# Placing the segments of a selective scan between those of a transformer stage: by even time, or by a table of room

### What does this kernel compute?

```python
h = tok(x)                         # windowed attention, 12 heads, queries pooled 2:1 -> (16, 128, 192)
h = h + linear_attn(norm(h))       # random features, M = 64; output projection; layer norm
h = h + moe(norm(h))               # top-1 of 3 experts, 192 -> 768 -> 192, gelu
h = h + selective_scan(norm(h))    # delta, B, C from x;  h_t = a_t * h_(t-1) + b_t;  y = sum_n h_n * c_n,  N = 16 states
h = h + mlp(norm(h))               # 192 -> 128 -> 192 -> 192, layer norm
```

### What does the change do?

A second table, M_ROOM, holds a number for each of the middle's 34 segments. In the fifth stage alone a scan segment's place is no longer taken as a share of the middle's time. It is taken as a share of the sum of M_ROOM, and the place is put where the middle, measured by M_TIMES, has used up that much room. The middle's places, and all other stages, are as before. No instruction is added or dropped; the order in which each engine meets those of the two threads is another.

```diff
+        M_ROOM = ([3, 2.5, 2.5, 0.6, 0.8, 0.6, 0.3, 0.3, 0.3, 1, 1, 1, 1, 1, 1.5]
+                  + [2, 1.5, 2, 1.3, 2.5, 2.5, 1.3, 3, 1.5, 3, 0.5, 0.5, 0.5, 0.5, 2.5, 3, 3, 1.5, 5])
...
+        def in_room(x):
+
+            left = x * sum(M_ROOM)
+            for k, room in enumerate(M_ROOM):
+                if left <= room or k + 1 == len(M_ROOM):
+                    return (sum(M_TIMES[:k]) + M_TIMES[k] * left / room) / sum(M_TIMES)
+                left -= room
...
-                order = sorted((a + (z - a) * sum(times[:k]) / sum(times), t, k) for t, (_, times, (a, z)) in enumerate(threads)
+                def place(t, times, a, z, k):
+                    x = a + (z - a) * sum(times[:k]) / sum(times)
+                    return in_room(x) if s == G and t == 1 else x
+
+                order = sorted((place(t, times, a, z, k), t, k) for t, (_, times, (a, z)) in enumerate(threads)
                                for k in range(len(times)))
```

### What did one profiled run look like?

How to read it: one execution, slowest core, us unless ns; L and a number is a source line. 1 busy time by engine, 2 the same in 40 slices (tenths; PEclk the granted TensorE clock), 3 DMA queues, 4 the chain that set the end, 5 groups by cost and what they waited for, 6 DMA issues and landing times.

```text
span 862.2 us, 12957 instructions
## 1 busy us (share of the span) xinstructions
PE 698.8 (81%) x4626; PEld 480.7 (56%) x4626; DVE 616.2 (71%) x1130; ACT 386.6 (45%) x648; POOL 338.6 (39%) x396
## 2 busy tenths in 40 slices
PE   2866699787799996799699996789699978859964
PEld 1655469676355773477255773467256745725532
DVE  4477664865687778975787778975784598369983
ACT  3256463355746432426646432426644243175520
POOL 5033131231267755532367755431324132125431
PEclk9988699889799996999699996999799899989995
DMA  6033320100000000000000000000000000000000
GB/s 192 19 118 108 123 73 13 74 14 1 1 13 1 13 1 13 0 14 2 19 13 1 13 2 0 1 2 1 19 1 1 1 0 1 2 19 1 1 1 18
DMA packets 8877, 19.59 MB, mean 23 GB/s; under 512 B 1992, under 2 KB 4712, under 8 KB 8048
## 3 DMA queue, kind: packets, MB, share of 16 engines
q1 hardware_dynamic: 7088, 15.63, 5.2%
q10 hardware_dynamic: 1728, 3.15, 1.3%
HBM read 17.20 MB, written 1.57 MB: 22 GB/s over the span
## 4 chain that ended last, share of the span: by engine, by line
PE 47%; DVE 29%; issue 9%; ACT 8%; POOL 5%; DMA 1%; DVEq 0%; POOLq 0%; SPq 0%; ACTq 0%
DVE scan_arena L1596 6%; PE ps L842 5%; PE ps L846 4%; PE ps L845 4%; PE ps L844 4%; PE ps L843 4%; PE ps L1144 4%; PE ps L1097 3%; POOL scan_arena L543 3%; PE ps L1073 2%; PE ps L1061 2%; PE ps L922 2%; DVE scan_arena L1587 2%; DVE t_mx L1403 2%; PE ps L1088 2%
## 5 line engine op out<-in xcount | busy, mean ns | idle before, releaser
L543 POOL TENSOR_TENSOR scan_arena<-scan_arena,s_x 128x512 f32<-128x512 f32 x96 | 123.4, 1286 | 161.1 <-ACT scan_arena L777 161.1
L842 PE MATMUL ps<-x_h,sw_h 128*128 128x512 f16 x192 | 78.3, 408 | 65.3 <-DVE scan_arena L1603 26.9
L768 ACT ACTIVATE scan_arena<-s_dt,a_all 128x512 f32<-128x512 f32 x96 | 68.5, 717 | 83.6 <-DVE scan_arena L1596 83.4
L1596 DVE TENSOR_TENSOR_SCAN scan_arena<-scan_arena 128x512 f32<-128x512 f32 x48 | 81.3, 1694 | 1.6
L536 POOL TENSOR_TENSOR scan_arena<-scan_arena 128x512 f32<-128x512 f32 x44 | 73.4, 1668 | 16.3 <-DVE scan_arena L1603 16.2
L845 PE MATMUL ps<-x_d,sw_d 128*128 128x512 f16 x192 | 78.3, 408 | 0.0
L846 PE MATMUL ps<-x_e,sw_d 128*128 128x512 f16 x192 | 78.2, 408 | 0.0
L844 PE MATMUL ps<-x_h,sw_l 128*128 128x512 f16 x192 | 78.2, 407 | 0.0
L843 PE MATMUL ps<-x_l,sw_h 128*128 128x512 f16 x192 | 78.1, 407 | 0.0
L842 PEld LDWEIGHTS ps<-x_h,sw_h 128*128 128x128 f16 x192 | 20.4, 106 | 94.1 <-DVE scan_arena L1587 34.5
L1603 DVE SCALAR_TENSOR_TENSOR scan_arena<-ps,scan_arena 128x512 f32<-128x512 f32 x96 | 66.0, 687 | 4.7 <-PE ps L846 2.4
(11 more groups left out here) (298 smaller groups left out, 1843.7 us busy)
## 6 DMA issues: line engine op xcount, KB each, us to landing
scan_arena<-in_w_scan_dram SPq DMA_DIRECT2D x5, 1280.0 KB
x_raw<-in_x_t_dram ACTq DMA_DIRECT2D x12, 256.0 KB, 2.7
scan_arena<-in_w_exp_dram SPq DMA_DIRECT2D x3, 768.0 KB
w<-in_w_dram SPq DMA_DIRECT2D x1, 1728.0 KB
out_dram<-scan_arena SPq DMA_DIRECT2D x4, 384.0 KB, 2.6
scan_arena<-in_w_att_dram SPq DMA_DIRECT2D x1, 1152.0 KB
scan_arena<-in_w_att_dram SPq DMA_DIRECT2D x1, 576.0 KB
s_dt<-in_x_t_dram SPq DMA_DIRECT2D x2, 256.0 KB, 5.9
```

Source lines behind the costliest of these rows:

```text
L543: tt(s_w[:, i % NW, :], s_w[:, i % NW, :], s_x[:, i // N1, :], ALU.mult).then_inc(s_wxs.sem, 1)
L768: act(s_a[:, i % NA_, :], s_dt[:, i // N1, :], ACT.Exp, scale=a_all[:, i:i + 1]).then_inc(s_as.sem, 1)
L842: mm(o, a[0], b[0], start=True, stop=False)
L1596: e.tensor_tensor_scan(s_h[:, i % NH, :], s_a[:, i % NA_, :], scan_in(g, i), 0.0, ALU.mult, ALU.add).then_inc(s_hs.sem, 1)
```

### What were the times without the change?

| what | value |
|---|---|
| median of 3 runs | 865.62 us (864.21 to 865.88) |
| the profiled execution's own time | 863.93 us |
| its span in the trace | 862.2 us |
| busy: PE, DVE, ACT, POOL | 698.8, 616.2, 386.6, 338.6 us |
| last operation of delta (L1575) of the fourth stage, and of the fifth | starts at 611.58 us, and at 766.77 us |

### Did it help?

New time over old: 1.0076, so slower.

The changed kernel takes 870.14 us, the median of 5 runs (869.63 to 874.72); the kernel before took 865.62 us in the 5 runs beside it. The ratio is 1.0076 (95% interval 1.0041 to 1.0111): slower by about 6.6 us, where the forecast was slower by 1.9. (The means of the runs, 871.3 and 864.7 us, lie 6.6 us apart, their medians 4.5 us.) The profiled execution took 872.42 us, 2.3 us above that median, with a span of 870.7 us (862.2 before).

A forecast was written before the change was run, and what follows sets the result against it. PE was taken as the limit through queries, features and keys times values, DVE through projection and norms. Tiles +0.6 to +1 us and tail +2 us made about +3 us, less gaps filled: 867.5 us, range 860.5 to 872.

The forecast's parts named there:

- gaps filled: Whole sum: about +3 us in all, less what may have been missed of gaps filled, giving 867.5 us.
- The tiles move from one full engine to another: +0.6 to +1 us.: Fifth stage's scan tiles: PE saving offset by waits and by tiles moved to segments 0 to 2 and 15 to 24.
- TensorE's saving: Segments 3 to 14: four tiles of PE leave, -10.4 us; opened waits +2 us; tiles into segments 0 to 2, +3.9 us.
- the 5.1 forecast: Segments 15 to 24, DVE full: two and a half tiles arrive, +6.6 us, perhaps 1.5 us of it in idle time.
- The prediction's way to the faster side: Segments 0 to 2 take tiles for nothing, 15 to 24 hide half; PE saving survives, 861 us; chance of faster 0.32.
- A last sum waits for its product, +1.3 us.: Scan's tail: the last sum waits for its product in front of the second expert, +1.3 us.
- The first MLP product comes onto that chain: +2.7 us, and the last expert is 2.5 us earlier.: Tail: product with copies joins chain between norm's apply and delta's transposes; MLP's transposes no longer hold PE before last expert.
- The final norm stands behind delta, +0.5 us.: End of the tail: the final norm now stands behind delta, +0.5 us.

### Why the prediction got the side and missed the size

Forecast: 867.5 us, slower by 1.9 us. Measured: slower by 6.6 us (ratio 1.0076, interval 1.0041 to 1.0111), 870.14 us. The terms of the forecast added up to 2.6 to 3 us; the 1.1 us taken off for gaps filled came from no row, and made the miss larger.

**The main cause.** The scan's tail (nine segments behind its last tile, 0 to 8: rest of the sums, norm, MLP, norm, output), not its tiles, makes the kernel slower. With the 48 tile segments alone placed by the table the kernel took 862.27 us beside 864.06 (ratio 0.9977, 0.9956 to 0.9997). With the nine tail segments alone placed by it, it took 873.41 us (ratio 1.0092, 1.006 to 1.0123). Two places do most of it: the MLP's input and first product behind the last norm's apply and in front of the transposes for delta, and the last sums in front of the second expert product. With both put back, and the norm between them (tail segments 0 to 4), 864.77 us were left beside 870.4 for the change.

**"The tiles move from one full engine to another: +0.6 to +1 us."** The direction of each part was right, the sum was not: the stage in the traces shows -1.3 us. TensorE's saving in queries, keys and features is larger than said: the stage is 7.1 us ahead at the projection, where 4.5 was forecast. Some 1.8 us of this is clock, which the sum did not have: the gap between the two groups of numerators shrinks from 4.4 to 2.6 us, as the granted clock in it is 0.50 before (681 to 685 us) and 0.94 after (675 to 678 us). This goes with the tiles' places (4.2 us with the tail alone by the table, 2.6 with the tiles alone), but what lowers the clock there is not shown. VectorE's full stretch takes back 4.7 us up to the router's index (2.4 us ahead there), near the 5.1 forecast. Another 1.1 us go between the router and the first expert's result (12.3 us with the tiles alone by the table, 11.2 before), which no term had; why is open. Timed alone, the tiles' places are worth 1.8 us less, not 1 more. The prediction's way to the faster side, in which TensorE's saving survives, came true for the tiles in its side, not in its size (its terms give them 5.1 us), and the tail undid it; those terms give about 862.5 us in all, not the 861 stated.

**"A last sum waits for its product, +1.3 us."** The wait is there, 0.88 us, but the term was sized at about a third and came out at 3.6 us: between router and first expert's result the stage takes 15.9 us with this sum by the table and 12.3 to 12.4 without. Besides the wait and the sum itself (0.76 us), the 30 matmuls of the second expert take 2.98 us instead of 1.68, at full clock in both; that makes 2.9 of the 3.6 us. Put back alone, this sum made no difference in the timed runs (870.61 us), while its trace is 2.2 us shorter in this stage than that of the repeated change. Intervals of some 3 us to each side leave room for both, and the fifth stage's start itself lies between 610.65 and 613.17 us in the traces, over work that no kernel changes. So the 3.6 us are shown in the traces, and not as a timed difference.

**"The first MLP product comes onto that chain: +2.7 us, and the last expert is 2.5 us earlier."** The mechanism was right, and the gain was near: 14.5 us from the first to the fourth expert's result become 12.5. The loss was sized at half: +5.8 us, from 6.4 to 12.2 us between the fourth expert's result and the low part for delta. The step that failed most is the duration of the product, which I took as it stood before, 2.1 us behind a busy TensorE. In its new place it is preceded by idle times of 3.33 and 2.13 us, and the granted clock is 0.50 from 757.6 to 766 us: the product takes 4.0 us, and the transposes behind it 1.9 instead of the 1.0 us that stood behind the apply. The rest is the evacuation of the product's input, 0.6 us on VectorE behind the copy of the channels. In every kernel that left the MLP at its even places the product took 2.1 us, with the tiles by the table or not. Matmuls of 512 columns for delta show the same two levels, 0.43 us from start to start in the slow stretch (766.09 to 766.52 us) and 0.22 us at full clock. In the Trainium skill, "TensorE: Matmul & The Clock Gate", the section "Wait — 56ns, not 53.3ns?" puts start-to-start of a 512-column matmul at 426.7 ns at 1.2 GHz and 215.7 ns at 2.4 GHz. The trace agrees with both levels. Behind the idle gaps the product's price has thus nearly doubled.

**"The final norm stands behind delta, +0.5 us."** It cost 1.2 us behind delta (96.7 us from there to the end of the span, 95.4 before). Ahead of delta the late tail segments, 5 to 8, cost another 1.1 us, in which the second MLP product stands between the transposes and delta's products instead of filling TensorE during the norm's apply. With only these and the tiles by the table, the kernel took 864.77 us where the tiles alone took 862.27. So a term of 0.5 us came out at 2.3.

By the traces the sum is -2.4 (tiles, to the router) + 4.7 - 1.9 (to the fourth expert) + 5.8 + 1.1 (to delta) + 1.2 (behind it) = +8.5 us, the difference of the two spans. The profiled execution of the change was 2.3 us over its median. Partly it was luck that the forecast came as near as it did: the last sum, the product and the late segments cost some 7 us more than said and the last expert gave back 0.6 less, while the tiles came out about 2 us on the other side.

### What carries over to other kernels?

A table of room is a table of what may run beside each segment at no cost; a segment that waits for another engine, or that others wait for, can cost far more than its busy time there. Order such chains by what waits behind them: here the 48 uniform tiles gained 1.8 us from the table and the nine dependent tail segments lost four to five times as much. Before a product moves behind idle gaps of TensorE, price it at the lower clock as well (4.0 us against 2.1 here, behind 3.33 and 2.13 us of idle time), and count the work that used to fill the gap.

### What did the runs show of the hardware?

Thirty matmuls of 128 columns whose weights are picked by a register took 1.68 us in the kernel before, where TensorE had over 2 us of other work running ahead of them, and 2.98 us when only a sum of 0.76 us stood between them and a semaphore wait of 0.88 us, with a granted clock of 1.00 in both stretches. All four kernels with the last sum in this place show 2.97 or 2.98 us, and the other four 1.67 or 1.68 us. The starts are then unevenly spaced:

```profile
733.10 0.22 PE L860 MATMUL ps<-x_h,w_l 128*128 128x128 f16 x1
733.21 0.22 PE L861 MATMUL ps<-x_d,w_d 128*128 128x128 f16 x1
733.32 0.21 PE L862 MATMUL ps<-x_m,w_e 128*128 128x128 f16 x1
733.44 0.23 PE L858 MATMUL ps<-x_h,w_h 128*128 128x128 f16 x1
733.50 0.22 PE L859 MATMUL ps<-x_l,w_h 128*128 128x128 f16 x1
```

Gaps of 0.11 and 0.06 us mix, and the timeline names no wait. Window of the same stretch:

```profile
733.00:736.00 3.00, 3.00 (x31) 2.35 (x31) 0.76 (x2) 0.00 (x0) 0.00 (x0) 1.00 0.00 0
```

It looks as if the sequencer, when it cannot run ahead, issues these at one in 0.1 us on average; that is argued from the traces, and no run isolates it.

A low granted clock does not always follow idle time. In the kernel before it was 0.50 from 681 to 686 us, though TensorE had been busy without a break since 660 us, with a clock of 1.00 up to 680 us. No run shows what lowered it.
